# Cross-attention values as two stacked products instead of three

### What is the reference?

```python
def _gqa(q, k, v):
    scale = 1.0 / np.sqrt(q.shape[-1])
    scores = jnp.einsum('bsghd,btgd->bghst', q, k) * scale
    p = jax.nn.softmax(scores, axis=-1)
    return jnp.einsum('bghst,btgd->bsghd', p, v)
...
kvx = jnp.einsum('bsi,oi->bso', cond, w_kv_x)
kx, vx = jnp.split(kvx, 2, axis=-1)
kx = _ln(kx.reshape(b, sc, g, d), kxln_w, kxln_b)
vx = vx.reshape(b, sc, g, d)
xout = _gqa(qx, kx, vx).reshape(b, s, nh * d)
```

### What was edited?

The cross values are kept twice on the partitions (heads in rows 0 to 63 and again in 64 to 127). GpSimd writes each normalised cross block twice, side by side, into a tile of its own, so that its transpose has the block on both halves of the partitions. ScalarE copies all 128 rows as f16; VectorE overwrites the lower half with the tails, now f16. One product over 128 rows then gives head by head plus head by tail, and one over 64 rows gives tail by head. The exponentials of the next item wait for the normalised write in place of the transposes.

```diff
-        vxhi = sb("vxhi", [SC, B * G * D], F16)
+        vxhi = sb("vxhi", [P, B * G * D], F16)
...
-        pxThi = sb("pxThi", [SC, 2 * S], F16)
-        pxTlo = sb("pxTlo", [SC, 2 * S], BF16)
+        pxT = sb("pxT", [P, 2 * S], F16)
+        probxx = sb("probxx", [P, 4, 2, SC], F32)
...
-                        sp.dma_start(vxhi[:, b * G * D:(b + 1) * G * D], vshi[rows, b // 2, :]).then_inc(s["ld_vx"], 16)
+                        for half in range(2):
+                            sp.dma_start(vxhi[SC * half:SC * half + SC, b * G * D:(b + 1) * G * D], vshi[rows, b // 2, :]).then_inc(s["ld_vx"], 16)
...
-                        last = nc.tensor.transpose(bank(5, P, h * S + t * P, SC), probx[:, (2 * h + t) * SC:(2 * h + t + 1) * SC], ident)
+                        last = nc.tensor.transpose(bank(5, P, h * S + t * P), probxx[:, 2 * h + t, :, :].rearrange("p r t -> p (r t)"), ident)
...
-                last = split3(bank(7), vxhi[:, vc], vxlo[:, vc], pxThi[:, :], pxTlo[:, :], True, True)
-                last.then_inc(s["Ox_ps"], 1)
+                mm(bank(7), vxhi[:, vc], pxT[:, :], True, False)
+                mm(bank(7), vxlo[:, vc], pxT[0:SC, :], False, True).then_inc(s["Ox_ps"], 1)
...
-                wait(act, "pxT_ps", i)
+                wait(act, "pxn_done", i)
...
-                copy(pxThi[:, :], bank(5, 512, 0, SC)).then_inc(s["pxThi_done"], 1)
+                copy(pxT[:, :], bank(5)).then_inc(s["pxThi_done"], 1)
...
-                V.tensor_tensor(pxTlo[:, :], bank(5, 512, 0, SC), pxThi[:, :], ALU.subtract).then_inc(s["pxTlo_done"], 1)
+                V.tensor_tensor(pxT[SC:P, :], ps[SC:P, 5, :], pxT[SC:P, :], ALU.subtract).then_inc(s["pxTlo_done"], 1)
...
-                px = probx.rearrange("p (n t) -> p n t", n=4)
-                PL.tensor_tensor(px, px, rinv[:, 4:8].unsqueeze(2).to_broadcast([P, 4, SC]), ALU.mult).then_inc(s["pxn_done"], 1)
+                wait(pool, "pxT_ps", i)
+                px = probx.rearrange("p (n t) -> p n t", n=4).unsqueeze(2).to_broadcast([P, 4, 2, SC])
+                PL.tensor_tensor(probxx[:, :, :, :], px, rinv[:, 4:8].unsqueeze(2).unsqueeze(3).to_broadcast([P, 4, 2, SC]), ALU.mult).then_inc(s["pxn_done"], 1)
```

More of the change, by code:

```diff
@@ L499, in _ @@
             transpose_heads(0, 8, 1, 1, 4)
-            pe.wait_ge(s["ld_vx"], 16 * 2 * B)
+            pe.wait_ge(s["ld_vx"], 16 * 3 * B)
             pe.wait_ge(s["vraw_done"], 1)
@@ L792, in proj_split @@
                 copy(phi[:, n * SLOT:(n + 1) * SLOT], ring[:, n % RING, :]).then_inc(s["raw_used_hi"], 1)
-            act.wait_ge(s["ld_vx"], 16 * 2 * B)
+            act.wait_ge(s["ld_vx"], 16 * 3 * B)
             proj_split(0)
@@ L1132, in proj_tail @@
                 V.tensor_tensor(plo[:, cols], ring[:, n % RING, :], phi[:, cols], ALU.subtract).then_inc(s["raw_used_lo"], 1)
-            dve.wait_ge(s["ld_vx"], 16 * 2 * B)
+            dve.wait_ge(s["ld_vx"], 16 * 3 * B)
             dve.wait_ge(s["lnT_ps"], 4)
```

### What did one profiled run look like?

How to read it: one execution, slowest core, us unless ns; L and a number is a source line. 1 busy time by engine, 2 the same in 40 slices (tenths; PEclk the granted TensorE clock), 3 DMA queues, 4 the chain that set the end, 5 groups by cost and what they waited for, 6 DMA issues and landing times.

```text
span 613.6 us, 14108 instructions
## 1 busy us (share of the span) xinstructions
PE 545.0 (89%) x4324; PEld 394.2 (64%) x4340; DVE 459.7 (75%) x892; ACT 385.1 (63%) x1009; POOL 246.8 (40%) x300
## 2 busy tenths in 40 slices
PE   3977567899999999999999999999986999999996
PEld 3857454676776777677677767767754455555554
DVE  5958977778877877887887888778798777665443
ACT  2538856776787677677767767776775554432221
POOL 1111144665566466656646665665654000000000
PEclk9989968999999999999999999999988999999999
DMA  7636531000000000000000000000002141001001
GB/s 250 195 104 191 184 95 53 21 2 0 0 0 0 0 0 0 0 0 0 0 0 0 0 0 0 0 0 0 0 3 71 32 115 40 1 2 34 0 0 36
DMA packets 9735, 21.91 MB, mean 36 GB/s; under 512 B 1921, under 2 KB 4449, under 8 KB 9714
## 3 DMA queue, kind: packets, MB, share of 16 engines
q1 hardware_dynamic: 9714, 21.64, 11.6%
HBM read 19.54 MB, written 1.05 MB: 34 GB/s over the span
## 4 chain that ended last, share of the span: by engine, by line
issue 31%; POOL 27%; PE 27%; DVE 9%; ACT 3%; DMA 1%; POOLq 1%; SPq 0%; DVEq 0%; ACTq 0%
PE ps L276 25%; POOL qklo L1296 10%; POOL rstd L1290 7%; POOL late L1307 7%; POOL vuse L1299 2%; POOL late L1313 1%; DVE wlo L923 1%; DMA ring<-in_wall 1%; PE ps L377 1%; DVE bn L876 1%; DVE plo L1132 1%; ACT q L620 1%; DVE var L999 0%; DVE xn L912 0%; DVE negmax L1030 0%
## 5 line engine op out<-in xcount | busy, mean ns | idle before, releaser
L276 PE MATMUL ps<-whi,xq 128*128 (+2 forms) x512 | 92.4, 248 | 2.8 <-DVE xq L940 1.6
L717 ACT ACTIVATE late<-ps,negmax 128x256 f32<-128x256 f32 x128 | 58.9, 472 | 55.1 <-DVE negmax L1030 55.1
L276 PE MATMUL ps<-wlo,xq 128*128 (+2 forms) x512 | 89.1, 248 | 0.0
L377 PE MATMUL ps<-cst,xn 128*128 128x128 f32 x320 | 53.8, 285 | 32.8 <-POOL late L1313 23.3
L620 ACT ACTIVATE q<-ps,aff 128x512 f32<-128x512 f32 (+2 forms) x98 | 71.5, 730 | 12.5 <-PE ps L377 6.3
L1305 POOL TENSOR_TENSOR late<-late,rinv 128x256 f32<-128x256 f32 x32 | 19.7, 616 | 139.4 <-DVE rinv L1038 139.4
L1296 POOL TENSOR_TENSOR qklo<-q,late 128x512 bf16<-128x512 f32 x64 | 74.0, 1156 | 4.0 <-DVE late L1020 4.0
L1290 POOL TENSOR_TENSOR rstd<-var,mhalf 128x10 f32<-128x10 f32 x32 | 64.1, 2004 | 23.3 <-DVE var L1003 23.3
L999 DVE TENSOR_REDUCE var<-sq 128x10 f32<-128x1280 f32 x32 | 47.5, 1485 | 34.0 <-ACT sq L694 34.0
L276 PE MATMUL ps<-xq,whi 128*128 128x512 f16 (+1 forms) x210 | 64.7, 385 | 0.9 <-DVE late L1230 0.7
L276 PE MATMUL ps<-phi,catq 128*128 (+1 forms) x256 | 60.2, 280 | 2.5 <-DVE catq L1072 2.5
(11 more groups left out here) (162 smaller groups left out, 1394.5 us busy)
## 6 DMA issues: line engine op xcount, KB each, us to landing
ring<-in_wall SPq DMA_DIRECT2D x16, 512.0 KB, 4.5
ring<-in_ffn SPq DMA_DIRECT2D x13, 384.0 KB, 3.2
ring<-in_wp SPq DMA_DIRECT2D x8, 512.0 KB, 3.7
x_sb<-in_x SPq DMA_DIRECT2D x1, 1024.0 KB, 5.8
out<-x_sb SPq DMA_DIRECT2D x2, 512.0 KB, 3.1
vxhi<-phi SPq DMA_DIRECT2D x4, 128.0 KB, 2.3
vxlo<-plo SPq DMA_DIRECT2D x4, 128.0 KB, 2.3
ring<-in_t SPq DMA_DIRECT2D x3, 96.0 KB, 2.3
```

The lines of the kernel that those rows point to most:

```text
L276: return nc.tensor.matmul(o, lhsT, rhs, start=start, stop=stop, **k)
L377: last = nc.tensor.transpose(bank(bk, P, h * S + t * P), xn[:, par, blk * D:(blk + 1) * D], ident)
L717: last = nc.scalar.activation(prob[:, n * S:(n + 1) * S], bank(3 + n // 2, S, (n % 2) * S), ACT.Exp, bias=negmax[:, n:n + 1], accum_out=rs ...
```

### How long did it take before?

| | |
|---|---|
| median of 3 runs | 614.52 us (614.34 to 615.97) |
| span of the profiled execution | 613.6 us |
| TensorE matmul busy | 545.0 us (89%) |
| VectorE busy | 459.7 us (75%) |
| ScalarE busy | 385.1 us (63%) |
| GpSimd busy | 246.8 us (40%) |
| mean granted TensorE clock | 0.977 |

### What happened to the run time?

Run time went up by 2.3%.

The changed kernel takes 629.44 us (median of 4 runs, 628.03 to 629.81) against 615.25 us for the kernel before on the same chip (median of 4 runs, one more than ahead of the prediction): ratio 1.0226, 95% interval 1.0203 to 1.0249. It is slower, by some 14 us.

A forecast was written before the change was run, and what follows sets the result against it. The prediction took one loop through TensorE, ScalarE, VectorE and GpSimd to set the pace of 31 steady items. Start 614.5 us, plus 10.5 for the items and 0.5 for the start, gave 625.5 us, range 620 to 629.

The forecast's parts named there:

- this loop and this mechanism: Steady items, 11.9 us apart: TensorE, idle 0.70 us for GpSimd's cross-block product, waits longer; net +0.34 us an item, +10.5 over 31.
- The price of the second copy: GpSimd cross-block product, 512 elements in place of 256: 1157 ns against 0.61 us, +0.55 us in each item.
- The value of the removed product: One of three 512-column TensorE products goes; they start 0.21 us apart inside the same loop, so -0.21 us an item.
- The copy and the subtraction behind the transposes: ScalarE's copy of the transposed block and VectorE's subtraction keep 512 columns and have slack.
- The start: Four more cross-value transfers in SyncE's queue, about 0.6 us each, before the last weight loads: 0 to 2 us, taken 0.5.
- the earlier squares would pay for the longer product: Slack in VectorE and GpSimd absorbs the longer product, leaving -0.21 x 31: 608 us; chance of faster 0.07.
- A product that costs less than its element count says: GpSimd's cross-block product cheaper than its size suggests: about 618 us; no chance of its own given.

### Why was the prediction right on the direction and short on the size?

The main cause of the measured outcome is the second copy of the normalised cross block on GpSimd. It lengthens one GpSimd instruction from 0.61 to 1.04 us, in a loop where TensorE already stood idle for that very instruction, 0.70 us in each item; TensorE's wake, its first instruction after that wait, moves from 0.74 to 1.17 us after the start of the product. With this second copy alone put into the old kernel the time was 628.5 us (ratio 1.0236), and with it alone taken out of the changed kernel 614.8 us (ratio 0.9999). The prediction named this loop and this mechanism, and gave slower a chance of 0.88; the forecast of 625.5 us, with a range to 629, was short of the measured 629.44. The step that failed is the gain from the removed product, which was to take 0.21 us off each item: in the changed kernel 0.03 us of it is left.

**The price of the second copy** was taken as +0.55 us an item, from a GpSimd subtraction of 512 elements (1157 ns) that has other operands. It measured +0.43 (1.04 against 0.61). The Trainium skill, page "Perfetto Trace Analysis", section "GPSIMD Engine Instruction", advises to time GpSimd by the distance between starts rather than by the reported span. Here both agree: the next GpSimd instruction starts 1.00 us after this product in the changed kernel (286.50 to 287.50) and 0.57 in the old one (279.19 to 279.76), again 0.43. The rows of that next instruction, before and then after:

```profile
279.76 1.97 POOL L1290 TENSOR_TENSOR rstd<-var,mhalf 128x10 f32<-128x10 f32 x1
```

```profile
287.50 2.15 POOL L1291 TENSOR_TENSOR rstd<-var,mhalf 128x10 f32<-128x10 f32 x1
```

**The value of the removed product** was taken as -0.21 us, "inside TensorE's part of the same loop". Taken out alone, from the old kernel, it is worth just that: 607.5 us, with the period down from 11.95 to 11.73 and the way from TensorE's wake to the squares on ScalarE down from 8.22 to 8.01 us (medians of 21 items). In the changed kernel that way takes 8.19. This is the step that failed. The gain is still there when the projections begin, 4.73 us after the wake in place of 4.94, and is lost behind that: eight 128-column projections take 0.62 us in place of 0.44, in gaps that no wait in the profile names. So the sum of an item is +0.43 - 0.21 + 0.18 = +0.40, and the measured 12.34 - 11.95 is 0.39, in place of the +0.34 of the prediction. That the item came out so near was luck: a second copy priced 0.12 too dear hid most of a gain that did not come.

**The source of those gaps** lies, as far as the runs show it, in TensorE's instruction stream. They stayed (0.61 us for the eight) when the second copy was taken out, so the longer GpSimd product is not it. With fixed addresses in these projections, so without the address instructions among them, they closed and the time fell from 629.4 to 624.0 us; every item then reads the same place too, which was not tried by itself. With the VectorE subtraction of the tails, for which TensorE waits some matmuls earlier, cut by 0.13 us, which lets VectorE's later work start 0.12 us earlier too, the period fell by 0.14 and the time to 625.0 us. The Trainium skill, page "Perfetto Trace Analysis", section "Sequencer Loop", says that an engine's sequencer pushes engine instructions into a queue and starts control instructions in its own microcode. The trace agrees in so far as the gaps went with the control instructions. Why the changed kernel falls into these gaps and the old one with a product fewer does not is only partly shown: its subtraction starts 0.12 us later, but delaying the old kernel's subtraction by 0.07 us opened no gap, although it then ended later (2.49 us after the wake) than the shortened one (2.41).

**The copy and the subtraction behind the transposes** were said to keep 512 columns and to have slack. The copy began 0.97 us after TensorE's wake in both kernels and took as long as before (0.60 against 0.59 us). The subtraction kept its width (0.69 against 0.68 us) but began 0.12 us later after TensorE's wake (1.86 against 1.74), and as the kernel with a subtraction shorter by 0.13 us lost 0.14 of its period, it had no slack.

**The start** was put at +0.5 us for four more transfers. The first cross product came 0.6 us later in this pair of profiles. But its start scatters: it came at 93.5 to 94.8 us in the four profiled kernels with four transfers and at 95.1 to 96.0 in the four with eight, so that the estimate was rather too small and its nearness to 0.6 luck. (That the transfers set this was not tried.) The 1.1 us of the first period were not foreseen. The longer product explains little of them: with the second copy alone in the old kernel this period was 16.06 us, with the second copy alone taken out of the changed kernel 15.91, beside 15.90 before. The rest goes along with a lower granted clock. A row of the windows view gives the stretch and its length, the busy time of PE, PEld, DVE, ACT and POOL, then the clock, the share of the DMA engines and their rate. The kernel before, from 95 to 107 us:

```profile
95.00:107.00 12.00, 9.38 (x65) 6.20 (x66) 8.89 (x14) 6.12 (x17) 5.05 (x4) 0.86 0.22 66
```

The changed kernel, same stretch:

```profile
95.00:107.00 12.00, 9.10 (x53) 5.61 (x52) 8.39 (x13) 5.04 (x10) 5.75 (x5) 0.72 0.14 37
```

Both are means of stretches at 2.4 and at 1.2 GHz, with more of the slower in the changed kernel (0.72 against 0.86). Where only the second copy was put in or only taken out, the mean of this stretch stayed at 0.86. What lowered the clock was not tried.

**What the forecast lacked** is 3.9 us. Of these, 0.7 lie in its starting point, 614.5 us, which with the fourth run became 615.25. The profiled spans account for 2.8 more (13.8 us where 10.5 + 0.5 were forecast): 1.5 in the 27 steady items (10.7 where 27 x 0.34 is 9.2), 0.8 in the first period, 0.4 in the last two, 0.1 at the start.

**The rivals**: that the earlier squares would pay for the longer product (608 us) did not come about; 608 us is what the kernel takes if only the product is removed. "A product that costs less than its element count says" (about 618 us) was half right: it took 1.04 us in place of 1.16, but the gaps made up for that.

### What carries over to other kernels?

Before work is moved from a busy engine to one that is 40% busy, look at which of its instructions the busy engine waits for: here the stretch of the one instruction at the end of a wait cost its whole 0.43 us in every item, whatever the engine's share. Price an instruction by one of its own form, at two sizes where possible, and not by another operation of the same size. And a matmul that is taken out pays only if the engine can go on at once, as it did in one kernel here and not in the other: look at the distances between the starts of the short matmuls behind it, since gaps there stand under no wait.

### What did the runs show of the hardware?

- A GpSimd product with a broadcast factor took 0.61 us for 256 elements on each partition and 1.04 for 512 (the same 256 written twice); a subtraction of 512 with an f16 operand and bf16 output took 1.16.
- A 512-column product over 64 rows that follows one over 128 rows started 0.31 us after it (291.41 to 291.72), where in the old kernel the three over 64 rows followed each other at 0.23 and 0.21. The product over 128 rows in turn started 0.11 us after the last score product ahead of it, where in the old kernel the one over 64 rows started 0.20 after. So the pair of one 128-row and one 64-row product was no shorter than two 64-row products: with either pair the projections behind it began 4.73 us after TensorE's wake.
- 128-column products with register addresses ran at 0.055 us from start to start in the old kernel with one product fewer, and with steps of up to 0.13 us in the changed one; with fixed addresses they ran without these steps there too.
